# Routed expert tiles: the transposes of the split products move from TensorE to transposing DMAs, two tiles at a time

## The diff under test

TensorE's three transposes of a tile are gone. ScalarE and VectorE split `hf` in SBUF, row by row, into a buffer `hr` that holds two tiles (128 x 2 x 768 in fp16), and one transposing DMA for each two tiles, from SBUF to SBUF on the sync engine's queue (`turn`), puts both halves of both into `hrT`. On that queue the loads of tiles 2p+4 and 2p+5 stand ahead of the turn of tiles 2p and 2p+1, and the row numbers of two tiles are read together. The down products come four tiles behind the up products, in two PSUM buffers in turn, and the last of them stand between the pieces of the shared expert's step 7.

```diff
--- before.py
+++ after.py
@@ -1441,7 +1441,7 @@
     identh, best, wshared, slot = moe.identh, moe.best, moe.wshared, moe.slot
     if True:
         NGB = 5
-        NXG = 4
+        NXG, NHR, NHT, LATER = 4, 2, 4, 4
         carve = moe.carve
         consts = moe.consts
         regions = consts[:, 0:NE]
@@ -1471,7 +1471,17 @@
                         flat_expo[3][:, 2 * D:4 * D], moe.vx[0][:, 0:2 * D])]
         gs, hf, hh, hl = moe.gs, moe.hf, moe.hh, moe.hl
         ps_g, ps_u, ps_d = moe.ps_g, moe.ps_u, moe.ps_d
-        half_of = lambda ps: ps[:, :].bitcast(FP16)
+        wide = 2 * NC * P
+        hr = [h[:, 0:2 * wide] for h in halfs[2:2 + NHR]]
+        hrT = [h.rearrange("p c t -> p (c t)") for h in (moe.hh[0], moe.hl[0], moe.hh[1], moe.hl[1])]
+
+        def turned(k):
+            at = k % 2 * wide
+            return hrT[k // 2 % NHT][:, at:at + wide].rearrange("p (l c t) -> p l c t", l=2, c=NC)
+
+        def split(k, half):
+            at = k % 2 * wide + half * NC * P
+            return hr[k // 2 % NHR][:, at:at + NC * P]
 
         f_c, f_after = moe.f_c, moe.f_after
         f_pad = sem("f_pad"); f_emap = sem("f_emap")
@@ -1481,8 +1491,9 @@
         f_out = sem("f_out")
         f_dch = sem("f_dch")
+        r_hx = [sem(f"r_hx{i}") for i in range(NHT)]
         r_g = sem("r_g"); r_u = sem("r_u"); r_si = sem("r_si"); r_hf = sem("r_hf")
-        r_ht = sem("r_ht"); r_hh = sem("r_hh"); r_hl = sem("r_hl"); r_y = sem("r_y"); r_ys = sem("r_ys")
+        r_hh = sem("r_hh"); r_hl = sem("r_hl"); r_y = sem("r_y"); r_ys = sem("r_ys")
         r_pad = sem("r_pad")
         r_st = [sem(f"r_st{i}") for i in range(3)]
         r_ga = [sem(f"r_ga{i}") for i in range(NGB)]
@@ -1493,24 +1504,42 @@
 
         @block.sync
         def _(eng):
-            def load(k):
-                if k == 0:
-                    eng.wait_ge(f_after, 2)
-                    for e in range(NE):
-                        end = eng.value_load(after[0:1, e:e + 1], min_val=e * REGION, max_val=e * REGION + TOK)
-                        eng.dma_start(expert_rows[bass.ds(end, P), :], zero_row[:, :]).then_inc(f_pad, 16)
-                    for i in range(3):
-                        eng.wait_ge(moe.s_sc[i], 64 * len(range(i, NB, 3)))
-                    eng.wait_ge(f_pad, 16 * NE)
-                    eng.wait_ge(f_rows, 1)
-                at = eng.value_load(rowmap[0:1, k:k + 1], min_val=0, max_val=XROWS - P)
+            def load(k, at):
                 if k >= NXG:
                     eng.wait_ge(r_u, k - NXG + 1)
                 eng.dma_start_transpose(xgT[k % NXG].rearrange("p l c t -> p (l c) t"),
                                         expert_rows[bass.ds(at, P), :]).then_inc(r_x[k % NXG], 16)
 
-            for k in range(NTILE):
-                load(k)
+            def rows_at(k, n):
+                _, found = nc.values_load_multi_w_load_instructions(rowmap[0:1, k:k + n], engines=[mybir.EngineType.SP],
+                                                                    min_val=0, max_val=XROWS - P)
+                return found
+
+            def turn(p):
+                last = min(2 * p + 1, NTILE - 1)
+                eng.wait_ge(r_hl, last + 1)
+                if p >= NHT:
+                    eng.wait_ge(r_y, 2 * (p - NHT) + 2)
+                cols = slice(0, (last - 2 * p + 1) * wide)
+                eng.dma_start_transpose(hrT[p % NHT][:, cols].rearrange("p (c t) -> p c t", t=P), hr[p % NHR][:, cols])\
+                    .then_inc(r_hx[p % NHT], 16)
+
+            eng.wait_ge(f_after, 2)
+            for e in range(NE):
+                end = eng.value_load(after[0:1, e:e + 1], min_val=e * REGION, max_val=e * REGION + TOK)
+                eng.dma_start(expert_rows[bass.ds(end, P), :], zero_row[:, :]).then_inc(f_pad, 16)
+            for i in range(3):
+                eng.wait_ge(moe.s_sc[i], 64 * len(range(i, NB, 3)))
+            eng.wait_ge(f_pad, 16 * NE)
+            eng.wait_ge(f_rows, 1)
+            for k, at in enumerate(rows_at(0, NXG)):
+                load(k, at)
+            for p in range((NTILE + 1) // 2):
+                k = 2 * p + NXG
+                if k < NTILE:
+                    for n, at in enumerate(rows_at(k, min(2, NTILE - k))):
+                        load(k + n, at)
+                turn(p)
             eng.wait_ge(moe.s_tw, 16 * NB)
             for blk in range(BEFORE // 2 + 1, NBLK):
                 shared_rows(eng, moe, hT_dram, blk)
@@ -1555,7 +1584,7 @@
 
             for n in range(FILL, BEFORE):
                 shared(n)
-            for k in range(NTILE + 2):
+            for k in range(NTILE + LATER):
                 if k < NTILE:
                     eng.wait_ge(r_g, k + 1)
                     if k >= 2:
@@ -1564,19 +1593,18 @@
                         eng.wait_ge(f_hf, NC * BEFORE)
                     eng.activation(gs[k % 2][:, 0:INTER], ps_g[k % 2][:, 0:INTER], ACT.Silu).then_inc(r_si, 1)
                 if 0 <= k - 1 < NTILE:
-                    eng.wait_ge(r_ht, k)
-                    if k - 1 >= 2:
-                        eng.wait_ge(r_y, k - 2)
-                    else:
-                        eng.wait_ge(f_dn, 2 * BEFORE)
-                    eng.activation(hh[(k - 1) % 2][:, :, 0:P],
-                                   ps_d[1 + (k - 1) % 2][:, 0:3 * P].rearrange("p (c t) -> p c t", c=3),
-                                   ACT.Copy).then_inc(r_hh, 1)
-                if 0 <= k - 2 < NTILE:
-                    eng.wait_ge(r_y, k - 1)
-                    if k - 2 >= 3:
-                        eng.wait_ge(r_st[(k - 2) % 3], 16 * ((k - 2) // 3))
-                    eng.activation(ys[(k - 2) % 3][:, :], ps_d[3][:, 0:D], ACT.Copy).then_inc(r_ys, 1)
+                    b = k - 1
+                    eng.wait_ge(r_hf, b + 1)
+                    p = b // 2 - NHR
+                    if p >= 0:
+                        eng.wait_ge(r_hx[p % NHT], 16 * (p // NHT + 1))
+                    eng.activation(split(b, 0), hf[b % 2][:, 0:NC * P], ACT.Copy).then_inc(r_hh, 1)
+                if 0 <= k - LATER < NTILE:
+                    b = k - LATER
+                    eng.wait_ge(r_y, b + 1)
+                    if b >= 3:
+                        eng.wait_ge(r_st[b % 3], 16 * (b // 3))
+                    eng.activation(ys[b % 3][:, :], ps_d[2 + b % 2][:, 0:D], ACT.Copy).then_inc(r_ys, 1)
             for n in range(BEFORE, len(STEPS)):
                 shared(n)
 
@@ -1698,7 +1726,7 @@
                     eng.wait_ge(r_si, k + 1)
                     eng.wait_ge(r_u, k + 1)
                     if k >= 2:
-                        eng.wait_ge(r_ht, k - 1)
+                        eng.wait_ge(r_hl, k - 1)
                     eng.tensor_tensor(hf[k % 2][:, 0:INTER], ps_u[k % 2][:, 0:INTER], gs[k % 2][:, 0:INTER],
                                       ALU.mult).then_inc(r_hf, 1)
                 if k % 4 == 3:
@@ -1706,8 +1734,7 @@
                 if k:
                     b = k - 1
                     eng.wait_ge(r_hh, b + 1)
-                    eng.tensor_tensor(hl[b % 2][:, :, 0:P], ps_d[1 + b % 2][:, 0:3 * P].rearrange("p (c t) -> p c t", c=3),
-                                      hh[b % 2][:, :, 0:P], ALU.subtract).then_inc(r_hl, 1)
+                    eng.tensor_tensor(split(b, 1), hf[b % 2][:, 0:NC * P], split(b, 0), ALU.subtract).then_inc(r_hl, 1)
             for n in range(BEFORE, len(STEPS)):
                 shared(n)
                 if n > BEFORE:
@@ -1720,11 +1747,11 @@
         def _(eng):
             mm = eng.matmul
 
-            def up(n):
+            def up(n, pieces=range(NC)):
                 blk, e = STEPS[n]
-                if e == 0:
+                if e == 0 and pieces[0] == 0:
                     eng.wait_ge(moe.f_ht[blk % 2], 16 * (blk // 2 + 1))
-                for c in range(NC):
+                for c in pieces:
                     k = NC * n + c
                     for half, o, s_out in ((0, ps_g[k % 2], f_gd), (1, ps_u[k % 2], f_ud)):
                         if merged(n, c) and half:
@@ -1745,7 +1772,6 @@
                 eng.wait_ge(f_acc, 2 * (n - 1))
                 if n == BEFORE:
                     eng.wait_ge(r_ys, NTILE)
-                    eng.wait_ge(r_hl, NTILE)
                 for j in range(BT):
                     last = shared_down(eng, moe, n, j, ps_d[2 * (n % 2) + j // 2][:, (j % 2) * D:(j % 2 + 1) * D],
                                        hh[n % 2], hl[n % 2])
@@ -1762,47 +1788,51 @@
 
             eng.wait_ge(f_emap, 1)
             experts = {}
-            for k in range(NTILE + 2):
-                if k < NTILE:
-                    experts[k] = e = eng.value_load(emap[0:1, k:k + 1], min_val=0, max_val=NE - 1)
-                    eng.wait_ge(r_x[k % NXG], 16 * (k // NXG + 1))
-                    for w0, o, s_out in ((0, ps_g[k % 2], r_g), (UP0, ps_u[k % 2], r_u)):
-                        if k >= 2:
-                            eng.wait_ge(r_si if w0 == 0 else r_hf, k - 1)
```

(75 more changed lines are left out.)

## The program it belongs to

```python
logits = x_flat @ gate_w.T
scores = softmax(logits)
_, topk_ids = top_k(scores, 2)
w = scores * one_hot(topk_ids, 8).sum(axis=1)
gu = einsum('nh,eih->nei', x_flat, experts_gate_up)   # h 256, i 2*352
h = silu(gu[..., :352]) * gu[..., 352:]
out = einsum('neh,ne->nh', einsum('nei,ehi->neh', h, experts_down), w)
shared = silu(x_flat @ shared_gate_w.T) * (x_flat @ shared_up_w.T) @ shared_down_w.T
out = out + sigmoid(x_flat @ shared_expert_gate_w.T) * shared
```

## Baseline

| | |
|---|---|
| measured, median of 3 runs | 860.8 us (858.66 to 860.89) |
| the profiled execution, its time and its span | 857.45 us, 855.2 us |
| busy in the span: TensorE, VectorE, ScalarE, GpSimd | 90%, 65%, 47%, 39% |
| TensorE busy from 560 to 740 us | 180 of 180 us, granted clock 1.00 |
| mean busy share of the 16 DMA engines there | 0.32 to 0.35 |

### Its profile

One profiled execution on the slowest core, in us unless ns is written; L12 is line 12 of the kernel. 1 busy time (PEld: TensorE's weight loads), 2 busy tenths in 40 slices (PEclk: granted clock), 3 DMA queues, 4 the chain that ended last, 5 costly groups with the idle time before them and its releaser, 6 DMA issues.

```text
span 855.2 us, 22758 instructions
## 1 busy us (share of the span) xinstructions
PE 766.4 (90%) x8336; PEld 492.2 (58%) x8336; DVE 555.2 (65%) x1174; ACT 403.1 (47%) x679; POOL 336.1 (39%) x498
## 2 busy tenths in 40 slices
PE   3788897978879999998989798999999999999996
PEld 2444454544545555554456456777777777756554
DVE  5676676868898888888656776433333333357777
ACT  3235655545556666665644552444444444433331
POOL 5142235277665555553321350111111111257773
PEclk9979999989999999999999999999999999999999
DMA  4644554545545555545320222333333333233643
GB/s 140 197 136 139 175 158 137 150 139 166 149 150 152 143 158 137 146 140 160 110 76 18 87 105 69 87 88 88 86 83 87 88 87 85 84 100 117 216 143 103
DMA packets 108540, 104.33 MB, mean 122 GB/s; under 512 B 52754, under 2 KB 87826, under 8 KB 108436
## 3 DMA queue, kind: packets, MB, share of 16 engines
q1 hardware_dynamic: 90868, 68.47, 29.2%
q0 software_dynamic: 9552, 26.10, 9.3%
q10 hardware_dynamic: 8016, 8.33, 3.1%
HBM read 52.78 MB, written 38.14 MB: 106 GB/s over the span
## 4 chain that ended last, share of the span: by engine, by line
PE 54%; DVE 18%; DMA 8%; ACT 7%; issue 7%; POOL 3%; SPq 2%; ACTq 1%; DVEq 0%; POOLq 0%
PE ps_st L1776 15%; PE ps_m L1798 8%; PE ps_st L1422 5%; PE ps_st L1064 4%; DVE mx L956 4%; PE ps_m L1138 4%; PE ps_o L1114 4%; DMA arena<-ffn_dram 2%; PE ps_o L1433 2%; DVE qk L1667 2%; PE ps_m L1204 2%; DVE xr L1679 2%; DMA sums<-odd 2%; DVE xr L1652 2%; PE ps_st L1082 1%
## 5 line engine op out<-in xcount | busy, mean ns | idle before, releaser
L956 DVE TENSOR_REDUCE mx<-ps_st 128x4 f32<-128x1024 f32 x128 | 155.5, 1216 | 29.1 <-PE ps_st L1082 21.2
L775 ACT ACTIVATE p<-ps_st 128x1024 f32<-128x1024 f32 x128 | 131.0, 1023 | 74.6 <-PE ps_st L1098 67.2
L1776 PE MATMUL ps_st<-fwh,p 128*128 x568 | 138.5, 313 | 0.0
L1529 POOL DMA_DIRECT2D sorted_out<-p x71 | 38.4, 541 | 198.9 <-ACT p L1579 194.9
L1776 PE MATMUL ps_st<-fwl,p 128*128 x284 | 88.8, 313 | 0.0
L1064 PE MATMUL ps_st<-maskq,identb 64*64 64x512 bf16 x512 | 53.1, 405 | 35.5 <-DVE mx L956 32.7
L1354 POOL DMA_INDIRECT expert_rows<-hrow,slot x64 | 64.7, 1011 | 44.8 <-DVE slot L1345 29.2
L1776 PEld LDWEIGHTS ps_st<-fwh,p 128*128 128x128 f16 x568 | 55.6, 98 | 26.3
L1064 PE MATMUL ps_st<-mb_k,identb 64*64 64x512 bf16 x256 | 51.9, 402 | 13.7 <-ACT p L775 12.1
L1537 POOL DMA_INDIRECT p<-sorted_out,xn x52 | 53.6, 1031 | 24.0 <-issue 12.8
L1422 PE MATMUL ps_st<-q,arena 128*128 128x512 f16 x264 | 59.2, 379 | 2.5 <-DVE qk L1667 2.5
(11 more groups left out here) (240 smaller groups left out, 1838.8 us busy)
## 6 DMA issues: line engine op xcount, KB each, us to landing
arena<-ffn_dram SPq DMA_DIRECT2D x20, 544.0 KB
sorted_out<-p POOLq DMA_DIRECT2D x71, 128.0 KB, 2.0
qk_scratch<-arena SPq DMA_DIRECT2D x32, 256.0 KB, 2.6
qk<-qk_scratch SPq DMA_DIRECT2D x44, 128.0 KB, 3.0
xr<-x_dram SPq DMA_DIRECT2D x8, 512.0 KB, 4.7
arena<-ctx_dram SPq DMA_DIRECT2D x16, 256.0 KB, 3.3
hT_dram<-hT ACTq DMA_DIRECT2D x16, 256.0 KB, 3.4
out_dram<-xr SPq DMA_DIRECT2D x16, 256.0 KB, 3.0
```

What stands on the lines that cost most here:

```text
L775: eng.activation(expo[n % 4][:, :, :], ps_st[pair["T", n]][:, :].rearrange("p (h q) -> p h q", h=4), ACT.Exp, scale=SCALE).then_inc(s_e, 1)
L956: eng.tensor_reduce(mx[b % 2][:, qt, :].rearrange("p (h g j) -> p h g j", h=2, g=HG)[:, :, hg, :], ps_st[pair["S", 8 * b + n]][:, :].rearr ...
L1529: eng.dma_start(sorted_out[k * P:(k + 1) * P, :], ys[k % 3][:, :]).then_inc(r_st[k % 3], 16)
L1776: last = mm(o[:, 0:INTER], xgT[k % NXG][:, xl, dc, :], (fwh, fwl)[wl][:, bass.ds(e, 1), w0 + dc * INTER:w0 + (dc + 1) * INTER], start=dc = ...
```

## Forecast, written ahead of the run

The prediction took the sync engine's queue as the new bound: loads 2.38, reading about 0.9 and transpose 2.5 us make 5.8 to 6.0 us per two tiles against 6.20 before, saving some 9 us: 851 us, range 835 to 882.

## Timing with the edit

The kernel now needs 2.6% more time.

The changed kernel takes 878.9 us (median, 877.2 to 885.0) against 858.3 us for the kernel before in the same comparison, ten executions of each. The ratio is 1.026, 95% interval 1.023 to 1.030: 20.6 us slower.

A forecast was written before the change was run, and what follows sets the result against it.

The forecast's parts named there:

- the price of the reading on the queue: Sync engine's queue, per two tiles: reading two row numbers together takes 0.9 us or a little more.
- the claim that four tiles of distance cover the split and the landing: Down products: over 8 us behind up products; copy, subtraction, issue and landing need 7 to 8 us, so wait mostly covered.
- the removed transposes are worth 23 us: TensorE, routed tiles: 0.33 us less in each of 71 tiles, 23 us off the stage were TensorE still the bound.
- the queue of the sync engine becomes the bound: Sync engine's queue: 5.8 to 6.0 us for two tiles against TensorE's 5.54 us, leaving some 9 us of gain.
- The term that was feared: Sync engine's queue: issue of one 128x1536 transpose per two tiles, between 1.19 and 3.57 us, taken as 2.5 us.
- The rival that the prediction named: Sync engine's queue: issue goes with columns, 3.57 us; two tiles about 6.9 us, kernel 25 us slower, 885 us; slower 0.32.

## Review

### Why the prediction was wrong

The cause of the loss, outright: the transposing DMA of the split products put two loops of dependent steps around TensorE, each slower than TensorE itself. One is the serial queue of the sync engine, 6.5 us for two tiles; the other is the way from an up product through split, transpose and landing back to the down product, 13.8 us for four tiles where TensorE needs 11.1. With the row numbers read ahead of that DMA and the down products six tiles behind, in place of four, the kernel took 847.0 us against 878.9 us for the change and 858 us for the kernel before; with only one of the two it took 870 us. Two steps of the prediction failed, the price of the reading on the queue and the claim that four tiles of distance cover the split and the landing, and either alone was enough to make the kernel slower than before.

- **That the removed transposes are worth 23 us: right.** The three transposes held TensorE 0.33 us in each of 71 tiles. With the transposing DMA left out, the first to the last up product took 191.8 us against 216.4 us before, 24.6 us less, and 2.77 us per tile. Some 2 us of these are two down products that now follow the last up product; the rest is the 23 us.
- **That the queue of the sync engine becomes the bound: right in kind, and the first step that failed, in the size of one term.** The prediction gave two tiles 5.8 to 6.0 us of the queue, below the 6.20 us of before, and so a gain of 9 us. It measured 6.2 to 6.6 us where the queue alone set the pace. The term that was feared, the issue of the wide transposing DMA, was put at 2.5 us and took 1.45 us. The term that was taken as known, reading two row numbers together at "0.9 us or a little more", took 2.1 to 2.6 us from the end of one issue to the next load; the prediction had read its 0.9 us between two small loads, with one number read. The reading instruction alone went from 0.27 us for one number to 1.53 us for two, because it now stood behind the wide DMA. Moved behind the two loads, it took 0.48 us.
- **That the four tiles of distance cover the rest: wrong, and the second step that failed.** Split, issue and landing were put at 7 to 8 us against over 8 us. In the trace, VectorE ends the split of a tile 3.9 us after its up products end (606.60 to 610.46 us), since ScalarE and VectorE do it behind the next tile's operations in their program order; the DMA then lands 3.7 to 6.2 us after its issue. That is 7.6 to 10.1 us, against 8.3 us from the end of the up products of a pair's second tile to the down products of its first (three up and three down products of other tiles, 2.77 us for one of each). So TensorE waited about 15 us for the turned data in the routed tiles, in 19 waits, and another 11.5 us in 33 pieces of 0.35 us before the up products, nearly all of which go away with those waits. Each of these 52 pauses costs, by estimate, some 0.16 us more than its wait: the matmul ahead of a pause is counted to its end, 0.27 or 0.31 us, where otherwise the next one starts 0.11 or 0.15 us after it. Together that makes some 35 of the 37.7 us by which the tiles take longer than without the transposing DMA (229.5 against 191.8 us). With six tiles of distance TensorE had no wait for the turned data left.
- **The rival that the prediction named, an issue in proportion to the columns, 885 us:** its time was close, its reason was not, and the closeness is in part luck. It gave issue and reading 4.5 us together (3.57 and 0.9). The wide issue took 1.45 us, and with the slow reading behind it the queue was held mostly 3.6 to 4.0 us; the rest of the loss came from the late landings and the ends of the stage, which the rival did not have. The test that told them apart was to put the reading elsewhere.
- **The ends of the stage.** From the last up product to the end of the kernel the change takes 6.8 us more (118.5 against 111.7 us), which the prediction left out. Some 2 us of it are the two down products that now stand there. The gathers of the routed rows begin 18.1 us after the last up product, against 9.0 us, as the last down products wait for the last DMAs and stand between pieces of the shared expert's work; from the first gather to the end it is 100.4 against 102.7 us. This part stays in the variant with both repairs (116.8 us, with some 4 us of down products that moved there), so that of the 20 us that its routed tiles save against before, some 11 us are left. Another 4.0 us lie ahead of the first routed tile, where the change alters nothing that TensorE was seen to wait for; the changed kernels of this study all start there 2.5 to 5.6 us later than the one profile of before, and no run was made on that.

What stays open: why the reading is slow behind a wide transposing DMA. That its place decides was shown; what it waits for was not. In the changed kernel it ended 2.8 to 3.3 us after the wide DMA's issue began in 28 of 33 cases, two of them with an issue of 2.2 to 2.3 us and a reading of only 0.8 us, which points to work of that DMA without showing it. Open too is why the wide DMA lands after anything from 3.7 to 6.2 us.

### What to carry to other kernels

When work moves from a full engine to a DMA, add up the issuing queue's whole cycle, with the small instructions between the DMAs priced where they will stand and not where they stood; and walk the loop of dependences once around, with each engine's program order in it, against the distance in tiles that the buffers allow. Where two such loops lie close together, repairing one alone shows little (8 to 9 us here) and looks like a refutation; try both repairs together (32 us) before a transfer is given up. A run that leaves the transfer out tells first what there is to be won.

### What the runs showed of the hardware

- An instruction (`TENSOR_LOAD`) that reads two numbers from SBUF into registers of the sync engine took 0.48 us behind two transposing loads of 128x512 and 1.53 us behind one transposing DMA of 128x1536 (medians of 35, nearly all of two numbers); in the kernel without the wide DMA it took 0.47 us. The Trainium skill, "Runtime: NRT & Kernel Launch", in its launch sequence, gives this kind of instruction some 1.3 us for registers read from HBM at launch; here it reads SBUF, and its time depends on what was issued ahead of it.
- The issue of a transposing DMA was not in proportion to its columns here: 1.19 us for 512 columns from HBM, 1.45 us for 1536 from SBUF; no run has both sizes from the same memory. A load issued right behind the wide one held the queue longer: 1.54 us in the median, against 1.19 us for the second load of a pair, in the kernel with the reading ahead and six tiles of distance.
- TensorE kept its pace at a granted clock of 1.00, the higher of its two levels, beside DMA engines that were busy 0.78 of the time, from 620 to 680 us in the kernel with the reading ahead and six tiles of distance:

```profile
620.00:680.00 60.00, 60.00 (x456) 44.30 (x454) 21.31 (x44) 27.13 (x65) 11.87 (x22) 1.00 0.78 164
```

The columns are stretch and length, then the busy time of TensorE, its weight loads, VectorE, ScalarE and GpSimd, the granted clock, the DMA share and GB/s. In the 60 us ahead of these TensorE was busy 58.41 us at a DMA share of 0.88. So the DMA engines' share alone, 0.33 before and 0.67 to 0.72 in the changed kernel, was not what held that kernel back.
